# Second layer's shared experts as 12 transposed dense units, with the weights split during the first layer and the routing tables late in TensorE's order

## The chip, the core and the metric

The kernel runs on one core of one Trainium2 chip. Its time is the device time of one execution in microseconds; the median of three runs of the kernel before is 563.62 us (563.01 to 565.44). The engines are named TensorE (PE, with its weight loads as PEld), VectorE (DVE), ScalarE (ACT), GpSimd (POOL) and SyncE (SP, which here only issues transfers).

## The reference

The input `x` is 8 batches of 128 tokens with 256 features (1024 tokens), in float32. Two layers follow; each adds a mixing step over time and then a mixture-of-experts step:

```python
x = x + conv_mixing(layernorm(x), ctx)          # layer 0: 16 heads, long convolution
x = x + moe0(layernorm(x))                      # 16 experts, top 6, shared expert of 352 hidden
x = x + wkv(layernorm(x), ctx)                  # layer 1: recurrence over 128 steps
x = x + moe1(layernorm(x))                      # below
```

The change is in the last of them:

```python
x  = w_norm * (inp * rsqrt(mean(inp * inp) + eps))
probs = softmax(x @ w_router)                   # 32 experts
w_topk, sel = top_k(probs, 4)                   # at most 128 tokens per expert are kept
for e in range(32):                             # on the gathered rows of each expert
    y[e] = (silu(buf[e] @ w_gate[e]) * (buf[e] @ w_up[e])) @ w_down[e]      # 256 -> 176 -> 256
out = sum over the 4 choices of w_topk * y
sh  = (silu(x @ sw_gate) * (x @ sw_up)) @ sw_down                           # 256 -> 704 -> 256
out = out + sigmoid(x @ w_shared_gate) * sh
return inp + out
```

The shared expert works on all 1024 tokens and has 704 hidden columns.

## The kernel before

Four blocks follow each other, each with one instruction stream for every engine; waits between engines are semaphores. They are the convolution (to about 70 us), the first layer's experts (about 72 to 300 us), the recurrence (300 to 346 us) and the second layer's experts (346 us to the end).

Exact float32 products are made from two-pass operands. A value is rounded to the type fp32r on ScalarE (the "high" part), and the remainder is the difference of the two, on VectorE or GpSimd (the "low" part). A product is high*high + high*low + low*high: three matmuls.

**First layer's experts** (lines 405 to 728). Shared and routed hidden columns are laid side by side and cut into 25 chunks of 128 columns. A chunk with one half of the tokens (512) is a unit, so there are 50 units. The product is transposed: hidden columns stand on the partitions, tokens are the free axis. A unit has 12 matmuls of 512 tokens for gate and up (L681), a silu on ScalarE (L537), the multiplication on VectorE (L585), rounding of the hidden values (L543), their remainder (L592), and 12 matmuls of 256 output columns (L694) that accumulate over all chunks in PSUM. TensorE runs unit n's gate and up, then the down projection of unit n-2.

**Second layer's experts** (function `routed`, L732 on). It begins with a layer norm on VectorE (L164 into `XG`), an RMS norm (L1079 into `XN`), transposes on TensorE (L177) and two copies of each quarter on ScalarE (L186 plain, L189 rounded). During this the four slices of the shared weights are rounded on ScalarE (L962) and GpSimd makes their remainders (L902). Then come 32 shared units: token tile i of 128 tokens by slice u of 176 hidden columns. In each TensorE does 6 matmuls of 352 columns (L1369), ScalarE a silu and a copy of the up part (L975, L1012), GpSimd the multiplication (L912), TensorE two transposes (L1398), ScalarE their copy (L981), and TensorE the down projection in plain float32 (L1405, shown as four rows). A finished token tile is scaled by its sigmoid on ScalarE (L950) and added to `X` by GpSimd (L896).

The routing runs beside these units on VectorE without a shared unit's work between: maximum and exponent, `choose` and selection, positions in each expert's queue, and for each of the four choices a one-hot matrix (L1165 to L1202). TensorE multiplies them into the tables of source rows: counts at unit 7 (L1333), the four table steps at units 11 to 14 (L1341). `tables_ok` then lets GpSimd gather. The first seven gathers (L877) are issued from unit 18 on, between multiplications.

**The expert stage** has one tile for each of the 32 experts, 128 gathered rows each. For tile j GpSimd gathers tile j+7 and then scatters result j (L883). TensorE transposes the rows of tile j+1 (L1350), transposes the hidden values of j-2, does gate and up of j and the down projection of j-2; ScalarE rounds rows and weights, VectorE makes remainders (L1251, L1243) and hidden values (L1261). SyncE loads the weights of two experts (704 KB) as soon as the remainders of those in the same slots are made. At the end the scattered results are read back choice by choice and added to `X`, which is stored.

## Time and profile before

| | |
|---|---|
| median of three runs | 563.62 us |
| the profiled execution, its own time | 564.14 us |
| its span, first to last instruction | 562.1 us |
| mean granted TensorE clock | 0.919 |
| busy: PE / PEld / DVE / ACT / POOL | 81% / 67% / 55% / 41% / 41% |
| first layer's experts | about 72 to 300 us |
| recurrence | 300 to 346 us |
| second layer: from its start to the first shared matmul | 346.2 to 363.45 us |
| second layer: the 32 shared units | 363.45 to 442.13 us |
| second layer: expert tiles and the sums | 442.13 to 562.1 us |

The 2.0 us between span and time lie outside the first and last instruction. A share of the whole span says little here, because the stages have different limits; so the rows below are cut by stage. In a row of the timeline the first number is the start in us from the span's start, the second the length; where several instructions are merged, the length runs from the first start to the last end. The granted clock is in parts of TensorE's full clock.

### The profile page before, as it was taken

The numbers are of one execution on the slowest core, as the hardware profiler recorded it, in microseconds if no ns is written. First come the engines' busy times: TensorE is split into PE (matmuls) and PEld (weight loads), VectorE is DVE, ScalarE is ACT, GpSimd is POOL, SyncE is SP. The second block draws the span as 40 slices with busy tenths as digits, with TensorE's granted clock in tenths as the row PEclk, the third lists the DMA queues.
The fourth block names the chain that finished last, engine by engine and source line by source line (L and its number), as shares of the span: only waits on it lengthen the run. The fifth ranks groups of instructions, "written<-read, shape, count | busy, mean of one in ns | idle before, by whom it ended". The sixth has DMA issues, their size and how long they took to land. (4 is left out here: it accounts for less than half of the span.)

```text
span 562.1 us, 7187 instructions
## 1 busy us (share of the span) xinstructions
PE 455.5 (81%) x2412; PEld 378.2 (67%) x2412; DVE 310.7 (55%) x548; ACT 232.1 (41%) x479; POOL 229.5 (41%) x217
## 2 busy tenths in 40 slices
PE   0899549999999999999994572399999997788920
PEld 0544348888888888888884231389999786687810
DVE  4799974634444444444437888849510274554516
ACT  1310064523434334333333753454354585676710
POOL 3499430024332332323320001363256277767535
PEclk9999859999999999999997777689999998988965
DMA  8700020095324423422004810200021077978574
GB/s 304 268 6 0 1 57 2 6 241 152 123 76 130 122 81 127 130 78 66 37 1 187 290 28 1 75 1 2 1 80 38 1 240 243 298 242 275 161 242 165
DMA packets 23584, 64.35 MB, mean 114 GB/s; under 512 B 3598, under 2 KB 10903, under 8 KB 22500
## 3 DMA queue, kind: packets, MB, share of 16 engines
q1 hardware_dynamic: 19611, 55.58, 31.2%
q0 software_dynamic: 3072, 8.12, 4.5%
q8 instruction: 19, 0.31, 0.2%
q10 hardware_dynamic: 864, 0.19, 0.2%
q14 instruction: 18, 0.14, 0.1%
HBM read 53.60 MB, written 10.55 MB: 114 GB/s over the span
## 5 line engine op out<-in xcount | busy, mean ns | idle before, releaser
L517 POOL TENSOR_TENSOR SGW<-SGF,CWB 128x512 f32<-128x512 f32 x44 | 60.2, 1368 | 147.5 <-ACT SGF L537 117.0
L681 PE MATMUL PS<-XHI,WHI 128*128 128x512 f32 x200 | 78.9, 394 | 1.4 <-DVE HF L585 1.0
L681 PE MATMUL PS<-XLO,WHI 128*128 128x512 f32 x200 | 78.4, 392 | 0.0
L681 PE MATMUL PS<-XHI,WLO 128*128 128x512 f32 x200 | 77.9, 389 | 0.0
L543 ACT ACTIVATE HHI<-HF 128x512 fp32r<-128x512 f32 x50 | 31.6, 632 | 111.1 <-DVE HF L585 69.6
L585 DVE TENSOR_TENSOR HF<-SGW,PS 128x512 f32<-128x512 f32 x44 | 30.3, 688 | 73.2 <-POOL SGW L517 73.2
L694 PE MATMUL PS<-WHI,HLO 128*128 128x256 f32 x200 | 56.6, 283 | 0.0
L694 PE MATMUL PS<-WLO,HHI 128*128 128x256 f32 x200 | 56.6, 283 | 0.0
L694 PE MATMUL PS<-WHI,HHI 128*128 128x256 f32 x200 | 56.5, 283 | 0.0
L592 DVE TENSOR_TENSOR HLO<-HF,HHI 128x512 fp32r<-128x512 f32 x50 | 34.6, 692 | 32.8 <-ACT HHI L543 32.1
L177 PE MATMUL PS<-IDENT,XN 128*128 128x128 f32 x48 | 10.8, 417 | 41.9 <-DVEq L168 26.7
L883 POOL DMA_INDIRECT y_rows<-Y,DST x32 | 35.1, 1096 | 22.8 <-ACT Y L1023 13.5
L681 PEld LDWEIGHTS PS<-XHI,WHI 128*128 128x128 f32 x200 | 37.8, 189 | 8.5 <-issue 2.0
L681 PEld LDWEIGHTS PS<-XHI,WLO 128*128 128x128 f32 x200 | 37.6, 188 | 8.3
L681 PEld LDWEIGHTS PS<-XLO,WHI 128*128 128x128 f32 x200 | 37.9, 189 | 6.1
L1251 DVE TENSOR_TENSOR XGL<-PS,XGH 128x256 fp32r<-128x256 f32 x32 | 13.6, 425 | 50.5 <-ACT XGH L998 49.3
L694 PEld LDWEIGHTS PS<-WHI,HHI 128*128 128x128 f32 x200 | 38.2, 191 | 2.0 <-DVE HLO L592 0.2
L694 PEld LDWEIGHTS PS<-WLO,HHI 128*128 128x128 f32 x200 | 38.2, 191 | 1.8
L177 PEld LDWEIGHTS PS<-IDENT,XN 128*128 128x128 f32 x48 | 9.6, 224 | 42.7 <-issue 16.1
L694 PEld LDWEIGHTS PS<-WHI,HLO 128*128 128x128 f32 x200 | 38.2, 191 | 0.0
L912 POOL TENSOR_TENSOR HID<-SG,UP 128x176 f32<-128x176 f32 x32 | 19.0, 595 | 46.8 <-ACT UP L1012 46.6
L877 POOL DMA_INDIRECT XG<-xn_rows,SRC x32 | 34.4, 1075 | 8.6 <-issue 6.9
(219 smaller groups left out, 1043.8 us busy)
## 6 DMA issues: line engine op xcount, KB each, us to landing
W<-in_w SPq DMA_DIRECT2D x24, 704.0 KB, 5.2
WRAW<-in_wall SPq DMA_DIRECT2D x25, 384.0 KB, 4.4
CWB<-cw_rows SPq DMA_DIRECT2D x8, 512.0 KB, 4.0
y_rows<-ZR SPq DMA_DIRECT2D x8, 512.0 KB, 5.4
TOEP<-in_toep SPq DMA_DIRECT2D x4, 512.0 KB, 10.6
CWB<-cw_rows SPq DMA_DIRECT2D x4, 448.0 KB, 3.8
CWB<-cw_rows SPq DMA_DIRECT2D x4, 384.0 KB, 3.8
SW<-in_sw SPq DMA_DIRECT2D x1, 1408.0 KB
```

What stands on the lines that cost most here:

```text
L177: last = nc.tensor.transpose(PS[:, 4 + n, j * P:(j + 1) * P], XN[:, b, k * P:(k + 1) * P], IDENT[:, :])
L517: nc.gpsimd.tensor_tensor(SGW[:, n % 2, :], SGF[:, n % 2, :], CWB[:, y % CWR, h * HT:(h + 1) * HT], ALU.mult).then_inc(f_weighted, 1)
L543: nc.scalar.activation(HHI[:, n % 3, :], HF[:, n % 2, :], ACT.Copy).then_inc(f_hhi, 1)
L585: nc.vector.tensor_tensor(HF[:, n % 2, :], factor[:, n % 2, :], PS[:, b_up + n % 2, :], ALU.mult).then_inc(f_hid, 1)
L592: nc.vector.tensor_tensor(HLO[:, n % 3, :], HF[:, n % 2, :], HHI[:, n % 3, :].bitcast(F32), ALU.subtract).then_inc(f_hlo, 1)
L681: last = nc.tensor.matmul(PS[:, bank, :], w[:, n // 2 % WCH, at:at + P], a[:, k, tokens(n), :].rearrange("p b t -> p (b t)"), start=(m == ...
L694: last = nc.tensor.matmul(out_, a[:, n % 3, t * P:(t + 1) * P], w[:, n // 2 % WCH, KT * 2 * P:], start=(c == 0 and t % 2 == 0 and m == 0), ...
L877: nc.gpsimd.indirect_dma_start(XG[:, j % GR, :], None, xn_dram[L], bass.IndirectOffsetOnAxis(ap=SRC[:, j:j + 1], axis=0)).then_inc(gathere ...
L883: nc.gpsimd.indirect_dma_start(y_dram[L], bass.IndirectOffsetOnAxis(ap=DST[:, j:j + 1], axis=0), Y[:, j % RING, :], None, bounds_check=K * ...
L912: nc.gpsimd.tensor_tensor(HID[:, n % 2, :], SG[:, n % 2, :], UP[:, n % 2, :], ALU.mult).then_inc(hid, 1)
L1251: nc.vector.tensor_tensor(XGL[:, s_, :, :], PS[:, b_tx + s_, 0:C].rearrange("p (k t) -> p k t", k=KT), XGH[:, s_, :, :].bitcast(F32), ALU. ...
```

## The change

The shared expert of the second layer takes the first layer's form. Its 704 hidden columns are padded to 6 chunks of 128. A chunk by one half of the tokens is a unit, so 12 units stand in place of 32, and the hidden values need no transposes. Its weights come as one array, `swall`, of the first layer's chunk layout (2304 KB in one transfer, in place of 1408 KB and 704 KB), and they are rounded and split during the first layer's units 29 to 41: six roundings on ScalarE, six remainders on VectorE. The work at the start of the second layer's experts that did this (L962, L902) is gone. The multiplication of silu and up, GpSimd's before, is VectorE's, and so is the addition of the shared result to `X`, now with the sigmoid in the same instruction. GpSimd keeps only eight additions of the normalized input, the gathers and the scatters. Queue counts stand ahead of unit 5 on TensorE, the four table steps ahead of units 8 to 11; on VectorE the four one-hots follow the hidden values of units 5 to 8. All gathers come after the tables. In the recurrence two buffers share memory with others (`TT` is `STEP`, `YF` is `BELOW`). The function `routed`, which served both layers, is written out for the second layer alone; its expert tiles keep their order.

```diff
@@ first layer, ScalarE and VectorE
+                    if n % 2 and n // 2 in range(14, 14 + NSC):
+                        if n // 2 == 14:
+                            act.wait_ge(loaded_shared, 16)
+                        nc.scalar.activation(SWHI[:, n // 2 - 14, :], SWRAW[:, n // 2 - 14, :],
+                                             ACT.Copy).then_inc(sw_hi, 1)
...
+                    if n % 2 and n // 2 in range(15, 15 + NSC):
+                        c = n // 2 - 15
+                        dve.wait_ge(sw_hi, c + 1)
+                        nc.vector.tensor_tensor(SWLO[:, c, :], SWRAW[:, c, :], SWHI[:, c, :].bitcast(F32),
+                                                ALU.subtract).then_inc(sw_lo, 1)
@@ second layer, GpSimd
-                        for u in range(SU):
-                            gp.wait_ge(sw_hi, u + 1)
-                            nc.gpsimd.tensor_tensor(SW1L[:, u, :, :], SW1[:, u, :, :],
-                                                    SW1H[:, u, :, :].bitcast(F32), ALU.subtract).then_inc(sw_lo, 1)
...
+                for h in range(2):
+                    gp.wait_ge(d_xlo, 2 * h + 2)
+                    gp.wait_ge(d_inp, h + 1)
+                    for i in range(4 * h, 4 * h + 4):
+                        nc.gpsimd.tensor_tensor(X[:, i, :], X[:, i, :], XG[:, i, :], ALU.add).then_inc(d_plain, 1)
+                gp.wait_ge(tables_ok, 1)
+                gp.wait_ge(d_rows, 16)
+                gp.wait_ge(d_plain, NB)
+                for j in range(GR - 1):
+                    gather(j)
@@ second layer, VectorE
+                def add_shared(h):
+                    dve.wait_ge(s_down, (h + 1) * NSC)
+                    dve.wait_ge(d_plain, 4 * h + 4)
+                    for i in range(4 * h, 4 * h + 4):
+                        nc.vector.scalar_tensor_tensor(X[:, i, :], PS[:, b_acc + i // 2 % 2, i % 2 * C:(i % 2 + 1) * C],
+                                                       SIG[:, i:i + 1], X[:, i, :], ALU.mult,
+                                                       ALU.add).then_inc(s_added, 1)
...
+                for n in range(NS):
+                    if n >= 1:
+                        shared_rest(n - 1)
+                    if n == NS - 1:
+                        tables_out()
+                    shared_hidden(n)
+                    if n == 1:
+                        largest()
+                    if n == 2:
+                        choose()
+                    if n == 3:
+                        select()
+                    if n == 4:
+                        positions()
+                    if n == NSC + 1:
+                        add_shared(0)
+                    if 5 <= n < 5 + K1:
+                        one_hots(n - 5)
+                    if n >= NS - WAHEAD:
+                        weights_rest(n - NS + WAHEAD)
+                shared_rest(NS - 1)
+                rows_rest(0)
+                for j in range(NT1):
+                    if j + 1 < NT1:
+                        rows_rest(j + 1)
+                    if j == 1:
+                        add_shared(1)
+                    hidden(j)
+                    if j + WAHEAD < NT1:
+                        weights_rest(j + WAHEAD)
@@ second layer, TensorE
+                def shared_gate_up(n):
+                    h, c = n // NSC, n % NSC
+                    pe.wait_ge(d_xlo, 2 * h + 2 if n else 4)
+                    if n >= 2:
+                        pe.wait_ge(s_silu, n - 1)
+                        pe.wait_ge(s_hid, n - 1)
...
+                for n in range(NS):
+                    if n == 5:
+                        queue_counts()
+                    if n >= NS - K1:
+                        tables(n - NS + K1)
+                    shared_gate_up(n)
+                    if n == 1:
+                        router()
+                    if n >= 2:
+                        shared_down(n - 2)
+                shared_down(NS - 2)
+                pe.wait_ge(tables_ok, 1)
+                rows_t(0)
+                shared_down(NS - 1)
+                for j in range(NT1):
+                    if j + 1 < NT1:
+                        rows_t(j + 1)
+                    if j >= 2:
+                        hidden_t(j - 2)
+                    gate_up(j)
+                    if j >= 2:
+                        down(j - 2)
```

GpSimd, start of the second layer's experts, before (L902 are the weights' remainders, L912 the multiplications, L918 the additions of the normalized input) and after:

```order
52 L902 TENSOR_TENSOR SW1L<-SW_1,SW1H 128x704 x4
53 L912 TENSOR_TENSOR HID<-SG,UP 128x176
54 L918 TENSOR_TENSOR X<-X,XG 128x256 x2
55 L912 TENSOR_TENSOR HID<-SG,UP 128x176
56 L918 TENSOR_TENSOR X<-X,XG 128x256 x2
```

```order
51 L1048 UNCONDITIONAL_BRANCH
52 L1069 TENSOR_TENSOR X<-X,XG 128x256 x8
53 L1054 DMA XG<-xn_rows,SRC 128x256 x8
54 L1060 DMA y_rows<-Y,DST 4096x256
55 L1054 DMA XG<-xn_rows,SRC 128x256
```

The four remainders and all multiplications are gone from GpSimd; eight gathers stand in one row behind the additions.

VectorE, from the tables to the first expert tile, before (L1233 to L1237 write the tables out, L1243 are remainders of expert weights, L1251 of gathered rows, L1261 hidden values) and after (L1290 to L1294, L1300, L1305, L1313; L1205 and L1212 are the shared units' hidden values and their remainders, L1219 the addition of the shared result):

```order
364 L1233 COPY WS<-PS 128x32
365 L1234 TENSOR_SCALAR DZ<-PS 128x32
366 L1235 SCALAR_TENSOR_TENSOR DF<-PS,DZ 128x32
367 L1236 CAST DST<-DF 128x32
368 L1237 TENSOR_SCALAR SRC<-DST 128x32
369 L1238 ISA
370 L1243 TENSOR_TENSOR W1L<-W_1,W1H 128x704 x2
371 L1251 TENSOR_TENSOR XGL<-PS,XGH 128x256 x2
372 L1261 TENSOR_TENSOR HID<-SG,PS 128x176
```

```order
396 L1293 CAST DST<-DF 128x32
397 L1294 TENSOR_SCALAR SRC<-DST 128x32
398 L1295 ISA
399 L1205 TENSOR_TENSOR HF<-SGF,PS 128x512
400 L1300 TENSOR_TENSOR W1L<-W_1,W1H 128x704
401 L1212 TENSOR_TENSOR HLO<-HF,HHI 128x512
402 L1305 TENSOR_TENSOR XGL<-PS,XGH 128x256 x2
403 L1313 TENSOR_TENSOR HID<-SG,PS 128x176
404 L1300 TENSOR_TENSOR W1L<-W_1,W1H 128x704
405 L1305 TENSOR_TENSOR XGL<-PS,XGH 128x256
406 L1219 SCALAR_TENSOR_TENSOR X<-PS,SIG,X 128x256 x4
407 L1313 TENSOR_TENSOR HID<-SG,PS 128x176
```

The tables now come one unit ahead of the last shared hidden values, and four additions stand inside the second expert tile.

TensorE, the first expert tiles after (L1418 transposes rows, L1431 is gate and up, L1440 transposes hidden values, L1453 is the down projection, L1408 the last of the shared down projections):

```order
1575 L1408 MATMUL PS<-SWHI,HLO 128x256
1576 L1418 MATMUL PS<-IDENT,XG 128x128 x2
1577 L1431 MATMUL PS<-W1H,XGH 128x352 x2
1578 L1431 MATMUL PS<-W1L,XGH 128x352 x2
1579 L1431 MATMUL PS<-W1H,XGL 128x352 x2
1580 L1418 MATMUL PS<-IDENT,XG 128x128 x2
1581 L1431 MATMUL PS<-W1H,XGH 128x352 x2
1582 L1431 MATMUL PS<-W1L,XGH 128x352 x2
1583 L1431 MATMUL PS<-W1H,XGL 128x352 x2
1584 L1418 MATMUL PS<-IDENT,XG 128x128 x2
1585 L1440 MATMUL PS<-IDENT,HID 88x128 x2
```

Between the first two tiles' gate and up products there are only row transposes now; before, a transpose of hidden values and a shared down projection stood there too.

## Rows read from the trace of the kernel before

**Rows 1.** Windows by stage, second layer; columns as in the first line.
```profile
core 0: us, PE busy (x) PEld busy (x) DVE busy (x) ACT busy (x) POOL busy (x), PEclk, DMA share, GB/s
346.20:363.45 17.25, 3.43 (x17) 3.06 (x17) 14.32 (x31) 8.00 (x15) 6.91 (x4) 0.55 0.13 43
363.45:442.13 78.68, 77.74 (x479) 71.82 (x479) 29.43 (x63) 37.37 (x112) 36.92 (x54) 0.98 0.09 26
451.25:540.50 89.25, 73.17 (x407) 64.78 (x405) 45.48 (x84) 57.80 (x144) 61.41 (x56) 0.94 0.76 239
```

**Rows 2.** Chain of waits, shared stage: start us, length us, what.
```profile
365.65 3.90 PE PS L1321 x32
...
381.82 0.43 PE PS L1333 x2
...
382.69 0.22 PE PS L1398 x2
...
384.73 0.22 PE PS L1398 x2
...
390.90 1.73 PE PS L1341 x16
```

**Rows 3.** Timeline of TensorE, one unit of the first layer: start us, us, what.
```profile
126.36 0.40 PE L681 MATMUL PS<-XHI,WHI 128*128 128x512 f32 x1
...
130.54 0.40 PE L681 MATMUL PS<-XHI,WHI 128*128 128x512 f32 x1
```

**Rows 4.** Timeline of VectorE and GpSimd: two normalizations, and GpSimd beside the second.
```profile
302.58 2.80 DVE L164 TENSOR_SCALAR XN<-X,MV,RSTD 128x256 f32<-128x256 f32 x8
...
348.57 8.08 DVE L164 TENSOR_SCALAR XG<-X,MV,RSTD 128x256 f32<-128x256 f32 x8
...
349.59 6.91 POOL L902 TENSOR_TENSOR SW1L<-SW,SW1H 128x704 fp32r<-128x704 f32 x4 [47.34 <-ACT SW1H L962]
```

**Rows 5.** Timeline: transposes ahead of both layers' units, and the last remainder in the first.
```profile
77.37 3.68 PE L177 MATMUL PS<-IDENT,XN 128*128 128x128 f32 x16 [10.59 <-DVEq L168]
...
358.71 3.43 PE L177 MATMUL PS<-IDENT,XN 128*128 128x128 f32 x16 [15.22 <-DVEq L1083]
...
82.59 0.69 DVE L645 TENSOR_TENSOR XLO<-PS,XHI 128x512 fp32r<-128x512 f32 x1 [0.29 <-ACT XNT L554]
```

**Rows 6.** Window with the lowest granted clock in the shared stage.
```profile
369.50:372.70 3.20, 3.20 (x14) 2.95 (x13) 0.85 (x2) 1.26 (x4) 0.40 (x2) 0.61 0.00 0
```

**Rows 7.** Timeline of VectorE, the router and the tables, first and last of each part.
```profile
374.15 0.42 DVE L1096 TENSOR_REDUCE MX<-EX 128x8 f32<-128x256 f32 x1 [3.67 <-ACT SIG L968]
...
377.07 0.95 DVE L1112 TENSOR_TENSOR EQ<-PR,M 128x256 f32<-128x256 f32 x1
...
381.31 0.69 DVE L1125 TENSOR_TENSOR_SCAN RK<-RES,SEL 128x256 f32<-128x256 f32 x1
382.72 0.42 DVE L1128 COPY TOT<-PS 128x256 f32<-128x256 f32 x1 [0.73 <-PE PS L1334]
...
389.24 1.22 DVE L1202 TENSOR_TENSOR OHA<-IOTA,CK 128x1024 f32<-128x1024 f32 x1
...
404.05 0.19 DVE L1233 COPY WS<-PS 128x32 f32<-128x32 f32 x1 [3.80 <-PE PS L1341]
```

**Rows 8.** Start of the expert stage: chain, GpSimd, gather instructions, transfers to landing.
```profile
442.13 1.24 PE PS L1369 x6
...
447.79 1.24 PE PS L1369 x6
...
451.25 1.02 POOL L883 DMA_INDIRECT y_rows<-Y,DST  x1 [2.31 <-ACT Y L1023]
...
L877 POOL DMA_INDIRECT XG<-xn_rows,SRC x32: 971/977/1572, 415.5 to 522.1; - x32
...
XG<-xn_rows,SRC POOLq DMA_INDIRECT x7, 2.9
...
XG<-xn_rows,SRC POOLq DMA_INDIRECT x25, 6.2
```

More of the change, by code:

```diff
@@ L28 @@
 FH = F // 2
-E0, K0, SU0 = 16, 6, 2
-E1, K1, SU1 = 32, 4, 4
+E0, K0 = 16, 6
+E1, K1 = 32, 4
+FS1 = 704
+NSC = 6
 NCH = 25
@@ L61, in done @@
         return self.n
-class Layer:
-    def __init__(self, number, experts, choices, slices, tiles):
-        self.number, self.experts, self.choices, self.slices, self.tiles = number, experts, choices, slices, tiles
 def build(nc, x, ctx_t, toep, d_skip, gate0, wall, decay, first, norm_w,
-          gate1, w1_1, w2_1, sw1_1, sw2_1, out):
+          gate1, w1_1, w2_1, swall, out):
     stack = ExitStack()
@@ L85, in build @@
         XNT = sb("XNT", [P, KT, NB, P])
-        SW1_1 = sb("SW1_1", [P, SU1, KT, 2 * F])
-        SW2_1 = sb("SW2_1", [FH, SU1, 2, C])
+        SWHI = sb("SWHI", [P, NSC, WCOL], F32R)
+        SWLO = sb("SWLO", [P, NSC, WCOL], F32R)
         GATE0 = sb("GATE0", [P, KT, E0])
@@ L662, in _ @@
                 v_sync()
+                dve.wait_ge(sw_lo, NSC)
             @block.tensor
@@ L1693, in _ @@
                 tokens_out(1)
-        lay1 = Layer(number=1, experts=E1, choices=K1, slices=SU1, tiles=NT1)
-        lay1.looped = False
-        lay1.wait_weights = lambda pe: None
-        lay1.counts_at, lay1.tables_at, lay1.gathers_at = 7, (11, 12, 13, 14), 18
-        lay1.expert_of = lambda pe, eti, j: None
-        lay1.ring_w1, lay1.w1, lay1.shared = ring_w1, W1_1, (SW1_1, SW2_1)
-        def load_rest(sp, w_lo, dn, ns):
-            def load_down(q):
-                sp.wait_ge(dn, ns + 4 * q - WR2 + 4)
-                s4 = 4 * q % WR2
-                sp.dma_start(W2_1[:, s4:s4 + 4, :, :],
-                             w2_1[:, 4 * q:4 * q + 4, :, :]).then_inc(ring_w2[s4 // 4], 16)
-            for g in range(WR // 2, E1 // 2):
-                sp.wait_ge(w_lo, 2 * g - WR + 2)
-                s2 = 2 * g % WR
-                sp.dma_start(W1_1[:, s2:s2 + 2, :, :], w1_1[:, 2 * g:2 * g + 2, :, :]).then_inc(ring_w1[s2 // 2], 16)
-                if g % 2 and g // 2 >= WR2 // 4:
-                    load_down(g // 2)
@@ L1718, in build, with wait_choice @@
-        lay1.load_rest = load_rest
-        def down1(pe, j, e):
-            q = j // 4
-            pe.wait_ge(ring_w2[q % 2], 16 * (q // 2 + 1))
-            return lambda k: W2_1[:, j % WR2, k, :]
-        lay1.down_weights = down1
-        routed(lay1)
+        def wait_choice(eng, k):
+            if k < K1 - 2:
+                eng.wait_ge(back_first, 16 * (K1 - 2))
+            else:
+                eng.wait_ge(back_next, 16)
+        d_var = sem("d_var"); d_std = sem("d_std"); d_ms = sem("d_ms"); d_msr = sem("d_msr"); d_inp = sem("d_inp")
@@ new lines, in build @@
+        d_xn = sem("d_xn"); d_tp = sem("d_tp"); d_xnt = sem("d_xnt"); d_xlo = sem("d_xlo"); d_rows = sem("d_rows")
+        d_logit = sem("d_logit"); d_shifted = sem("d_shifted"); d_exp = sem("d_exp"); d_sel = sem("d_sel")
+        d_counts = sem("d_counts"); d_onehot = sem("d_onehot"); d_table = sem("d_table"); tables_ok = sem("tables_ok")
+        s_gate = sem("s_gate"); s_up = sem("s_up"); s_silu = sem("s_silu"); s_hid = sem("s_hid")
+        s_hhi = sem("s_hid_hi"); s_hlo = sem("s_hid_lo"); s_down = sem("s_down"); s_added = sem("s_added")
@@ new lines, in build @@
+        d_plain = sem("d_plain")
+        gathered = [sem(f"gathered{i}") for i in range(GR)]
+        scattered = [sem(f"scattered{i}") for i in range(RING)]
+        tx = sem("tx"); xgh = sem("xg_hi"); xgl = sem("xg_lo"); gu = sem("gu"); silu = sem("silu")
+        hidx = sem("hid_experts"); ta = sem("ta"); at = sem("at"); dn = sem("dn"); yout = sem("yout")
+        w_hi = sem("w_hi"); w_lo = sem("w_lo"); stored = sem("stored")
+        back_first = sem("back_first"); back_next = sem("back_next")
@@ L1780, with shared_chunks @@
     }
-    s1 = np.stack([g["L1_ffn_sw_gate"].reshape(C, SU1, F), g["L1_ffn_sw_up"].reshape(C, SU1, F)], 2)
-    a["sw1_1"] = rows_first(s1.transpose(1, 0, 2, 3).reshape(SU1, C, 2 * F))
-    a["sw2_1"] = halves(g["L1_ffn_sw_down"].reshape(SU1, F, C))
+    def shared_chunks(gate, up, down):
+        pad = [(0, NSC * P - FS1), (0, 0)]
+        both = np.stack([np.pad(gate.T, pad), np.pad(up.T, pad)]).reshape(2, NSC, P, KT, P).transpose(4, 1, 3, 0, 2)
+        rows = np.pad(down, pad).reshape(NSC, P, C).transpose(1, 0, 2)
+        return np.concatenate([both.reshape(P, NSC, KT * 2 * P), rows], 2)
+    a["swall"] = shared_chunks(g["L1_ffn_sw_gate"], g["L1_ffn_sw_up"], g["L1_ffn_sw_down"])
     nc = bacc.Bacc("TRN2", target_bir_lowering=False, num_devices=1)
```

1048 lines of the change are left out of this document (393 added, 655 removed).

## The prediction

> **What bounds the kernel now.** I read the windows by stage first, because a share of the whole span mixes stages with different limits. From 363.45 to 442.13 us, the 32 shared units, TensorE is busy 77.74 of 78.68 us at a granted clock of 0.98; no other engine reaches half of the stage [rows 1]. There a removed TensorE cycle is a removed cycle of the end. Ahead of it, from 346.20 to 363.45, VectorE is busy 14.32 of 17.25 us and TensorE almost idle: a chain of normalizations and transposes. In the expert stage TensorE is busy 73.17 of 89.25 us, the DMA engines 0.76 of the time, and the rest is waiting for gathered rows [rows 1]. The change leaves that stage's loop as it is and only changes how it is entered.
>
> Second view: the chain of waits, which in the shared stage is TensorE alone. From one unit's hidden transposes at 382.69 to the next at 384.73 are 2.04 us; the router costs 3.90, the two count products 0.43 each, one table step 1.73 [rows 2]. Third view: the timeline, for what the new form costs. The first layer already runs it: from one unit's first matmul at 126.36 to the next at 130.54 are 4.18 us, with silu, rounding and remainder all hidden [rows 3].
>
> **The change, part by part.** All times are of the profiled execution: 562.1 us of span, 564.14 us of time. The median is 563.62, 0.5 lower.
>
> *Start of the stage.* Eight normalizations took 2.80 us in the recurrence's block and 8.08 us here, with the same shape. What differs is GpSimd, which works on its four weight remainders from 349.59 for 6.91 us [rows 4]. Those are gone. XN, the transposes and everything else wait for this chain, so the full difference counts: 8.08 - 2.80 = **-5.3 us**. The Trainium skill ("SBUF — State Buffer", "Who interferes with whom") calls the VectorE/GpSimd port pair an exclusive lock, taken by a tensor_scalar in its two-port mode, which fits these two rows.
>
> *First matmul.* Before, it waited for the plain copies only: 363.45 - 358.71 = 4.74 us after the transposes began. Now unit 0 waits for all four remainders. In the first layer, with the same steps, the fourth ended 82.59 + 0.69 - 77.37 = 5.91 us after its transposes began [rows 5], with the start some 6.0. That is **+1.2 us**. GpSimd's additions of the normalized input now fall beside the last two remainders. The nearest row is a 256-column comparison at 0.95 us where its like takes 0.42 [rows 7], some 0.5 each, so at most +1.0 more. I take 0. The same section of the Trainium skill says that an instruction with one SBUF input does not contend with GpSimd; these read PSUM and one SBUF tile, so by that rule too the addition is 0.
>
> *Shared stage.* Before 442.13 - 363.45 = 78.7 us, up to the first expert tile's gate and up. After, at full clock: 12 units x 4.18 = 50.2; router 3.9; counts 2 x 0.43 = 0.9; tables 4 x 1.73 = 6.9; two row transposes, about 0.5 (two hidden transposes took 0.22 [rows 2]). Sum 62.4. To that come waits for VectorE, which I walked unit by unit. Its router parts are choosing (374.15 to 378.02, 3.9 us), selecting (to 382.00, 4.0) and positions with the first one-hot (382.72 to 390.46, 7.7) [rows 7]; each unit adds a hidden value and a remainder, some 1.4. Together, with four one-hots of about 2.9 and everything else, VectorE has some 45 us of work in 62, so it isn't the bound, but it is late at two places. Selecting stands behind unit 3's hidden value, and TensorE wants the counts at unit 5: I get about 0.8 us of wait. The first down projection of the second half waits for the addition of the first half's result, which stands behind unit 7's hidden value: 0.5 us. Between down and next unit the table steps find their one-hots ready, because those are made three units earlier. So 63.7 us, **-15.0 us**. Bounds: 0 wait, or about 1 us at six of the router's pieces.
>
> *Cover of the gathers.* Before, seven gathers were issued from 415 us on, more than 20 us ahead of need. Now they follow the tables. After the last table step VectorE writes the tables in five small operations of about 0.19 [rows 7], GpSimd issues a gather (0.98 us [rows 8]) and it lands 2.9 us later, if the queues are empty as they were there [rows 8]: about 5 us. TensorE has one gate and up and two downs meanwhile, 4.18 + a third of 4.18 = 5.6. The first gather is just hidden. Later ones come 1.3 us apart, against two rows in quick succession, and from the second on a 704 KB weight load starts beside them; in the expert stage gathers took 6.2 us [rows 8]. I take +0.7, bounds 0 and 6.2 - 2.9 = +3.3.
>
> *Entry into the expert stage.* Before, the third tile's gate and up began 447.79 - 442.13 = 5.66 us after the first [rows 8], because the last two shared down projections, their transposes and the last shared result stood between. Now only row transposes do, and the path of tile 2 is transposes, rounding, remainder: about 3.3 us. With the late gathers 4.0, so **-1.7 us**. VectorE's four additions in tile 1 (4 x about 0.45) delay hidden values that TensorE wants two tiles later, and cost nothing unless gathers are late too.
>
> *From the first scatter on* (451.25 [rows 8]) nothing is changed: one gather and one scatter alternate on GpSimd and the stage runs at its own pace. I take 0, with +/-2 us for another phase against the weight loads.
>
> *Clock.* Between 369.50 and 372.70 it was 0.61 with TensorE never idle [rows 6]; the levels are 1.2 and 2.4 GHz. What stood before that was the router and 15 us without a matmul. The same comes again with other work in it. At 0.98 of the stage it is part of the before, and my sum for after is at full clock, so I add 3.20 x 0.39 = **+1.2 us**; bounds 0 and, if the first 10 us of units run at the lower level, +5.
>
> *First layer and load.* Six roundings and six remainders go into units of 4.18 us in which a rounding and a remainder of the same size are made every second unit already; the other two engines' work per unit is below 3 us, and TensorE waits for none of it. 0, at most +1. The weight load is 200 KB larger, at about 20 us, for use some 180 us later: 0. The recurrence's shared buffers add no wait.
>
> Sum: -5.3 + 1.2 - 15.0 - 1.7 + 1.2 = -19.6. 564.14 - 19.6 = 544.5, and 0.5 lower for the median: **544.1 us**, -3.5%.
>
> **The rivals.**
> 1. *Late gathers.* For: gathers take 6.2 us in company, and GpSimd's issue of one ranges from 971 to 1572 ns [rows 8]. Seven issues of 1.5 instead of 1.0 make the last one 3.5 us later. VectorE's two-input remainders run beside them, where before it was nearly idle. The Trainium skill ("SBUF — State Buffer", "SBUF: two separate sides") warns that a DMA issued by GpSimd can seem blocked while VectorE holds the port in a two-port mode. Against: the gathers are wanted at 2.26 us steps in the end. Price: 3.3 + 3.5 = 6.8 less the 0.7 counted, so 550 us.
> 2. *VectorE or the clock holds the dense units.* Six waits of 1 us in place of 1.3, and half clock for some 4 us more: 4.7 + 2 = 551. For: in unit 4 VectorE has 7.7 us of positions and one-hot near it, and the lower clock did appear in this stage [rows 6, 7]. Against: 4.18 per unit with everything hidden in 200 us of the first layer [rows 3].
> 3. *Slower than before.* TensorE runs the dense stage at 1.2 GHz. A stage of 62.4 us would then take 125, and the time would be 544 + 61 = 605. It decides from 19.6 us of full-speed work done at half clock on, a third of the stage. For: rows 6. Against: TensorE is not idle between units, and in the 68 us after that window and in the whole first layer the clock stayed up; the stage before had 0.98 in spite of the fall [rows 1].
> 4. *The gain is given back in the expert stage.* That stage has a pace of its own (89.25 us for what TensorE does in 73.17 [rows 1]), but it begins when the tables are ready, and nothing in it depends on the absolute time. Entering in worse phase with the loads costs 3 to 4 us: 548. All of it given back would need 19 us of new waits, for which I find no row.
>
> **How the numbers follow.** Forecast 0.6 (own range 540 to 547.5); rival 1 0.14, rival 2 0.1, rival 4 0.06; rival 3 0.03; gain larger than all bounds, below 540, 0.04; gain gone altogether 0.03. Low end: no waits, no late gather, no lower clock and better phase, 544.1 - 1.3 - 0.7 - 1.2 - 1 = 540. High end takes in rivals 1, 2 and 4: 552. Anything within 0.5% of 563.6 (2.8 us, about what a measurement can tell) needs 17 us of mistake. Faster 0.94, same 0.02, slower 0.04.
>
> **What would show it.** Right: the eight normalizations of the second layer's experts take about 2.8 us; the first unit's matmul stands about 6 us after the transposes; 4.2 us per shared unit at clock 1.00; one TensorE wait below 1 us at the counts; the first expert tile's gate and up about 64 us after the first unit, at about 423 us of the span; third tile about 4 us later; then 111 us from the first scatter to the end. Wrong: TensorE waiting at the row transposes for gathers longer than 2 us at tiles 0 to 3 (rival 1); waits for VectorE at several units, or a window at 0.5 (2, 3); more than 114 us from the first scatter on (4).

## The result and the profile after

Measured side by side, the changed kernel took 548.67 us (median of 4 runs, 548.30 to 549.48) and the kernel before 564.53 (4 runs, 563.01 to 566.45). The ratio is 0.972 with a 95% interval of 0.970 to 0.974. The forecast was 544.1 with a range of 540 to 552: the sign came and about four fifths of the gain, and the time lies in the range. It lies outside the narrower range of 540 to 547.5 that the prediction had given to its own sum, in the part that was added for the rivals. The same kernel, timed again on another chip, took 549.06 (6 runs, ratio 0.973).

The profiled execution took 549.48 us, its span 547.6, at a mean granted clock of 0.916 (before 0.919). Its windows by stage, in the columns of [rows 1]: the start of the stage, the shared units up to the first expert gate-up, the entry up to the first scatter, and as long a stretch of the expert stage as there.

```profile
347.58:360.78 13.20, 3.68 (x17) 3.14 (x17) 10.59 (x34) 6.49 (x12) 1.93 (x3) 0.50 0.24 81
360.78:427.80 67.02, 67.02 (x393) 59.33 (x394) 41.82 (x90) 19.87 (x32) 8.64 (x11) 0.93 0.05 14
427.80:435.20 7.40, 6.47 (x40) 5.48 (x39) 6.13 (x14) 5.33 (x13) 2.98 (x5) 1.00 0.47 137
435.20:524.45 89.25, 74.58 (x407) 65.85 (x405) 45.45 (x84) 57.89 (x144) 60.27 (x55) 0.92 0.75 235
```

The shared stage took 67.02 us instead of 78.68 and TensorE is busy in all of it: not one wait. But its granted clock is 0.93 where before it was 0.98 [rows 1]. The two kernels' stretches side by side, before and after, in us:

| stretch | before | after | difference | forecast |
|---|---|---|---|---|
| start of the second layer's expert stage, on the span's axis | 346.19 | 347.58 | +1.4 | 0 |
| up to the first shared unit | 17.26 | 13.20 | -4.1 | -4.1 |
| shared stage, up to the first expert gate-up | 78.68 | 67.02 | -11.7 | -13.8 |
| from there to the first scatter | 9.12 | 7.40 | -1.7 | -1.7 |
| from the first scatter to the end | 110.85 | 112.4 | +1.6 | 0 |
| sum | | | -14.5 | -19.6 |

The clock loss is visible in the chain of waits (start, duration, what) and in the windows (the third number from the right is the granted clock). First the chain of the changed kernel at the first three units, then the windows of the same stretch.

```profile
360.78 8.46 PE PS L1395 x24
369.24 3.49 PE PS L1365 x32
372.73 4.42 PE PS L1395 x12
377.15 1.41 PE PS L1408 x12
```

```profile
360.70:365.00 4.30, 4.22 (x10) 3.36 (x11) 0.02 (x1) 1.20 (x2) 3.70 (x6) 0.50 0.00 0
365.00:369.20 4.20, 4.20 (x17) 3.32 (x17) 1.38 (x2) 1.23 (x2) 0.00 (x0) 0.82 0.00 0
369.20:372.70 3.50, 3.50 (x34) 3.50 (x33) 0.69 (x1) 1.91 (x2) 0.00 (x0) 1.00 0.00 0
372.70:377.20 4.50, 4.50 (x15) 3.55 (x15) 1.46 (x4) 2.37 (x4) 0.00 (x0) 0.62 0.00 0
377.20:427.80 50.60, 50.60 (x325) 45.61 (x324) 38.29 (x84) 13.24 (x22) 5.01 (x5) 1.00 0.06 18
```

L1395 is a unit's gate and up (12 products, 2.80 us at full clock), L1365 the router, L1408 a unit's down. The first two units took 8.46 us instead of 5.60 and the unit behind the router 4.42 instead of 2.80: 4.5 us of low clock, 0.50 in the first window, against the 1.2 of the forecast. From 377.20 on the clock is 1.00 and a unit costs 2.80 + 1.41, or 2.85 + 1.42 beside the table steps.

The start of the stage, in VectorE's timeline of the changed kernel (start, duration, engine, line, operation; it answers [rows 4]):

```profile
349.96 2.80 DVE L160 TENSOR_SCALAR XG<-X,MV,RSTD 128x256 f32<-128x256 f32 x8
...
353.04 3.38 DVE L1189 SCALAR_TENSOR_TENSOR XN<-XG,RSTD,NORM_W 128x256 f32<-128x256 f32 x8
```

### The profile page after: what moved, and what is told of

Its sections match the earlier page's. It is cut to its first block and busy times, and to the rows that moved or that the text cites. A ratio compares the mean times of both kernels' runs of the same rounds, so it can differ in the third digit from the quotient of the medians.

```text
span 547.6 us, 6784 instructions
## 1 busy us (share of the span) xinstructions
PE 444.8 (81%) x2316; PEld 364.7 (67%) x2316; DVE 325.1 (59%) x588; ACT 217.2 (40%) x401; POOL 197.5 (36%) x173
## 5 line engine op out<-in xcount | busy, mean ns | idle before, releaser
L297 POOL TENSOR_TENSOR KV<-CT 128x1024 f32<-128x1024 f32 x16 | 30.8, 1943 | 16.6 <-PE PS L398 9.1
L1453 PE MATMUL PS<-W,AT 88*128 88x256 f32 x128 | 35.4, 401 | 1.7 <-ACT AT L1123 1.2
L1300 DVE TENSOR_TENSOR W1L<-W,W1H 128x704 fp32r<-128x704 f32 x32 | 28.5, 891 | 12.1 <-ACT W1H L1133 12.1
```

What stands on the lines that cost most here:

```text
L297: nc.gpsimd.tensor_tensor(KV[:, h % KVR, :, :, :], c.rearrange("p n (i o) -> p n i o", o=1).broadcast_to([P, KT * NB, HD, HD]), c.rearrang ...
L1300: nc.vector.tensor_tensor(W1L[:, e % WR, :, :], W1_1[:, e % WR, :, :], W1H[:, e % WR, :, :].bitcast(F32), ALU.subtract).then_inc(w_lo, 1)
L1453: last = nc.tensor.matmul(PS[:, b_dn + j % 2, 0:C], AT[:, j % 2, k, :], W2_1[:, j % WR2, k, :], start=(k == 0), stop=(k == 1))
```

## The experiments

All are the changed kernel with one edit (e11 has two, e12 a third on top of them), except one that starts from the kernel before. Times are medians; a ratio is against the kernel before on the same chip, whose medians were 564.3, 565.0 and 564.5 in the three groups of runs. Twelve profiles of kernels whose first layer is the same (or nearly) give a yardstick for noise: VectorE's step ahead of the normalizations began between 346.44 and 348.27 us, and from the first expert gate-up to the end of the span were 117.7 to 121.6 us.

**The kernel again (c1).** No edit.

> The changed kernel itself, on this chip, as the measure for the runs beside it. 548.7 us, within 1.5 us. In the profile the unit behind the router takes either 2.9 or 4.4 us: the kernel with late one-hots had the same instructions up to there as the changed kernel and took 2.89 where the other took 4.42.

549.06 us, ratio 0.973 (0.969 to 0.976). This profile started the stage 1.1 us earlier than the first one did (346.54 against 347.61), and its first two units took 7.42 us instead of 8.46, with the same instructions:

```profile
359.70 7.42 PE PS L1395 x24
...
370.61 4.42 PE PS L1395 x12
```

So most of the "+1.4" in the table is the spread between executions, and the clock's part has a spread of its own: 15.3 us here from the first unit to the first down, 16.4 in the first profile.

**Twice the splitting in the first layer (e10).**

```diff
-    nc.scalar.activation(SWHI[...], SWRAW[...], ACT.Copy).then_inc(sw_hi, 1)
+    for again in range(2):
+        act.wait_ge(sw_hi, 2 * (n // 2 - 14) + again)
+        nc.scalar.activation(SWHI[...], SWRAW[...], ACT.Copy).then_inc(sw_hi, 1)
     # and the remainder on VectorE likewise
```

> The changed kernel with each of the six roundings and six remainders of the shared weights in the first layer done twice. Theory A: in the first layer they stand where TensorE is the bound and cost nothing, once or twice: the time of the changed kernel beside it, within 0.7 us. Theory B: they hold the first layer's units; the changed kernel's second stage began 1.4 us later than before's, and with as much again it begins 1.4 us later still: 550.

547.94 us, ratio 0.971 (0.969 to 0.974). With the roundings and remainders doubled (5.1 more us of ScalarE, 5.8 of VectorE) the stage began at 346.67, the third earliest of the twelve. No cost of the splitting shows.

**GpSimd kept busy beside the normalizations (e3).** Four two-input subtractions of 704 columns, as the kernel before had them; their results go unused.

```diff
+    gp.wait_ge(d_ms, 1)
+    for u in range(4):
+        nc.gpsimd.tensor_tensor(Y[...][:, 0:704], SWHI[:, u, 0:704], SWLO[:, u, 0:704], ALU.subtract)
```

> The changed kernel with four two-input subtractions of 128x704 put back on GpSimd beside the eight normalizations (their results are used by nobody). Port theory: the normalizations take about 8 us in place of 2.80 and the time rises by 5.0 to 5.5 us, to 554. Rival (the normalizations were slow for another reason, as their operands or the end of the recurrence): they stay at 2.8 us and the time at 548.7.

553.78 us, ratio 0.984 (0.980 to 0.988). The two timelines, VectorE and GpSimd, of this kernel:

```profile
348.79 8.29 DVE L160 TENSOR_SCALAR XG<-X,MV,RSTD 128x256 f32<-128x256 f32 x8
...
357.36 3.38 DVE L1194 SCALAR_TENSOR_TENSOR XN<-XG,RSTD,NORM_W 128x256 f32<-128x256 f32 x8
```

```profile
348.89 7.07 POOL L1067 TENSOR_TENSOR Y<-SWHI,SWLO 128x704 f32<-128x704 f32 x4 [46.98 <-DVEq L1189]
```

8.29 us where 2.80 stood, +5.5: the 8.08 of before [rows 4] is back, with none of the old weights' work, and the time rose by 5.1 us as expected. GpSimd's four subtractions beside the normalizations are the cause; whether their reading or their writing does it was not separated.

**The kernel before, with its remainders moved behind the normalizations (e4).**

```diff
     if L == 1:
+        gp.wait_ge(h_ok, 2)
         for u in range(SU):
             gp.wait_ge(sw_hi, u + 1)
```

> The kernel before with one edit: GpSimd starts the four weight remainders when the eight normalizations are done. Port theory: the normalizations take 2.8 us, and the time falls by about 5 us (at most 1 us of it lost where the remainders run beside the two-input RMS products), ratio 0.991 to 0.992. Then a third of the change's gain is not of the dense form at all. Rival: no more than 1 us, because the remainders are now late for the first units.

565.11 us, ratio 1.002 (1.000 to 1.004): nothing won, a miss for the expected 5 us. The timelines of VectorE and GpSimd of this kernel:

```profile
349.30 2.80 DVE L164 TENSOR_SCALAR XG<-X,MV,RSTD 128x256 f32<-128x256 f32 x8
...
352.38 8.95 DVE L1080 SCALAR_TENSOR_TENSOR XN<-XG,RSTD,NORM_W 128x256 f32<-128x256 f32 x8
```

```profile
352.25 7.09 POOL L903 TENSOR_TENSOR SW1L<-SW,SW1H 128x704 fp32r<-128x704 f32 x4 [49.82 <-DVEq L168]
```

The normalizations took 2.80 us as expected, and the next step of VectorE, which reads two tiles of SBUF, took 8.95 instead of 3.38. The stall moved one step down the same chain. The Trainium skill ("SBUF — State Buffer", "Who interferes with whom") says that a VectorE instruction with two SBUF inputs contends with a GpSimd instruction that reads SBUF; this trace agrees, with +5.57 us beside 7.09 us of GpSimd. The other reason that was named, remainders too late for the first units, did not hold: they ended at 359.34, and the first unit at 364.47 waited for ScalarE's copies. So moving GpSimd's work behind the first step alone does not win the 5.3 us; taking it out of this stretch, as the change does, wins them. Moving it behind both steps was not run.

This kernel shows one thing more. TensorE has the same instructions as in the kernel before, and its first 12 products took 3.89 us instead of 2.21, because it came into them at the low clock:

```profile
364.50:367.00 2.50, 2.50 (x9) 2.50 (x10) 1.23 (x1) 2.06 (x4) 0.00 (x0) 0.50 0.36 122
```

**TensorE led in ahead of the transposes (e1).**

```diff
+    for m in range(18):
+        nc.tensor.matmul(PS[:, 0, :], SWHI[:, 0, 0:P], SWHI[:, 0, 0:512], start=True, stop=True)
     to_features(pe, d_xn, d_tp)
```

> The changed kernel with 18 added 512-column matmuls on TensorE into an unused bank, in the 7 us in which it waits for the second layer's normalizations. Clock theory (the 3.3 us that my sum missed are the lower clock in the first unit and a half, 8.46 us in place of 5.56, and in the unit behind the router, 4.42 in place of 2.80): the first two units take about 5.6 us and the time falls by 2.9 to 4.5 us, to 544 to 546. Rival (the first units are slow for another reason, as their operands or late remainders): the first two units still take 8.4 us and the time is 548.7 or above.

548.71 us, ratio 0.974 (0.970 to 0.978): a miss. Windows of this kernel, for the 18 products, the transposes with the pause behind them, the first two units, the router, and the unit behind it:

```profile
347.90:355.10 7.20, 6.99 (x18) 5.18 (x18) 6.21 (x27) 1.67 (x3) 0.00 (x0) 0.61 0.01 2
355.10:360.61 5.51, 2.19 (x17) 1.72 (x17) 4.38 (x8) 4.79 (x9) 1.93 (x3) 0.98 0.54 181
360.61:367.90 7.29, 7.29 (x27) 5.84 (x27) 1.38 (x2) 2.35 (x4) 3.58 (x6) 0.78 0.02 7
367.90:371.99 4.09, 4.09 (x34) 4.09 (x33) 0.69 (x1) 1.91 (x2) 0.00 (x0) 0.83 0.00 0
371.99:377.27 5.28, 5.28 (x13) 4.12 (x14) 1.45 (x3) 2.36 (x4) 0.00 (x0) 0.50 0.02 5
```

The clock rose with the leading products and was 0.98 over the 5.51 us that followed, of which TensorE was busy only 2.19; then it fell again, to 0.78 in the first two units. What these gained (1.2 us) the router and the unit behind it lost (0.6 and 0.9).

**The router ahead of unit 0 (e2).** The call of the router moves from behind unit 1 to ahead of unit 0, where it waits for the plain copies only.

> The changed kernel with the router's 33-column products ahead of the first shared unit, not behind the second. Theory that the fall of the clock behind the router comes from the thin products themselves: the fall (3.2 us at half clock) moves with them, and all of the first three units run near half clock or the fall vanishes in the cold start, so at most 1.6 us is won, plus 0.7 us because the router starts before the last remainder: 546.5 to 548. Rival (the fall comes a fixed while after work resumes, whatever is run): it stays near 373 us and only the 0.7 us is won.

549.17 us (546.43 to 553.61), ratio 0.977 (0.971 to 0.983): above the 546.5 to 548 that was expected, with a wide spread. The router took 7.04 us instead of 3.49, all at 0.50, and the first two units 7.06 at a mean of 0.80, so its head start was eaten; and the chain then ran through VectorE's router steps to the counts. There was no second fall: from 369.50 on the clock stayed at 1.00, also near 373 us, where the rival of this run had it.

**The router's products spread among those of units 0 and 1 (e9).**

```diff
     last = nc.tensor.matmul(PS[:, bank, :], w[...], a[...], ...)
+    if n < 2 and m < 4:
+        router(8 * n + 4 * side + m)      # one product of the sixteen
```

> The changed kernel, with the router's sixteen products issued one by one between the products of units 0 and 1 instead of in one piece behind unit 1. Theory A: the clock falls behind the router because the router's narrow products are all that TensorE does there for 3.5 us; spread among products of 512 columns they don't let it fall, so units 0 and 1 with the router take about 8.5 + 3.5 = 12 us as now, unit 2 takes 2.8 instead of 4.4 us, and the time is 547.1 (0.3% below the changed kernel's 548.7). Theory B: the second fall follows on the rise whatever stands there; the total from the first unit to the first down product stays 16.4 us and the time 548.7, with 0.7 us either way. A granted clock of 1.00 in the 4 us behind unit 1 decides for A.

554.15 us, ratio 0.981 (0.978 to 0.983): 5 us slower than the changed kernel, which neither theory had. Windows of this kernel, first the two units with the router in them, then the third:

```profile
361.10:377.52 16.42, 16.42 (x55) 14.31 (x56) 1.38 (x2) 2.35 (x4) 3.58 (x6) 0.50 0.00 0
377.52:382.39 4.87, 4.87 (x17) 3.89 (x17) 2.04 (x4) 3.05 (x5) 0.00 (x0) 0.67 0.00 0
```

For 16.42 us TensorE was never idle and the clock stayed at 0.50, the lower level. The router's products have 33 columns beside the units' 512. With them mixed in the clock did not rise until they were over; from 382.39 on the units ran at 1.00 and there was no second fall. Both theories missed: mixing did not keep the clock up, and from the first unit to the first down product were 21.3 us instead of 16.4. What it is in the mixed products that goes with the low clock stays open.

**TensorE kept at work until unit 0 (e12).** On top of e11 below (early tables): the 18 products, and 10 more behind the transposes, so that the pause ahead of unit 0 is filled.

> The kernel of the run before with 18 products of 512 columns ahead of the transposes and 10 more behind them, so that TensorE works until the first dense unit can start (their results go unused). Theory A: the pauses of TensorE ahead of the first unit brought the clock down again when only the transposes were led in; with them filled it stays at 2.4 GHz, the first two units take 5.7 instead of 8.5 us, and with the router and the unit behind it 12.0 instead of 16.4 (or 14.8 where the second fall is absent): 3 to 4.5 us below the run before, 543.5 to 545. Theory B: the clock of this stretch isn't in the hands of what stands ahead of it; it falls somewhere in it all the same, and the 10 products cost up to 2 us where they run at 1.2 GHz: between 0 and 2 us above the run before.

547.39 us, ratio 0.968 (0.964 to 0.972). One of its six executions took 1168.54 us and is outside the interval; the trace is of another execution and can't explain it. The other five took 544.25 to 550.38. The chain of this kernel at the same place, and windows from the pause on:

```profile
360.98 5.87 PE PS L1403 x24
366.85 3.49 PE PS L1373 x32
370.34 2.89 PE PS L1403 x12
```

```profile
355.40:360.98 5.58, 4.50 (x26) 3.48 (x26) 4.43 (x8) 4.79 (x9) 1.93 (x3) 1.00 0.53 178
360.98:366.85 5.87, 5.87 (x27) 4.78 (x27) 1.38 (x2) 2.36 (x4) 3.66 (x6) 1.00 0.03 9
366.85:370.34 3.49, 3.49 (x33) 3.49 (x33) 0.69 (x1) 1.91 (x2) 0.00 (x0) 1.00 0.00 0
370.34:373.23 2.89, 2.89 (x15) 2.34 (x15) 1.45 (x3) 1.91 (x4) 0.00 (x0) 1.00 0.02 6
```

The clock stays at 1.00 through all of it: 12.25 us from the first unit to the first down instead of 16.4 (c1: 15.3). From the first unit to the first expert gate-up were 63.64 us, against 66.0 (c1) to 67.8 (e11) with the falls. In the pause TensorE was busy 4.50 of 5.58 us where e1 had 2.19 of 5.51. The Trainium skill ("TensorE: Matmul & The Clock Gate", "What's actually happening") puts it as "the default state is throttled, and activity releases the throttle": these two kernels agree, with 1.00 in the first two units where the pause was filled and 0.78 where it was not. In e9 the clock stayed at 0.50 although TensorE was never idle. The gain at the end is less sure than in the stage: 1.7 us below c1 and 2.1 below e11 on the same chip, where 3 to 4.5 below e11 were expected, with intervals that overlap. In the profile the stage behind the first gate-up was the longest of all (121.6 us, e11 118.1).

**Seven units in each half (e5).** The last slice of the weights is used twice, so the output is another one; the run counts for its time alone.

```diff
-    w[:, c, col:col + P]
+    w[:, min(c, NSC - 1), col:col + P]      # the last slice used twice; n runs over 14
```

> The changed kernel with seven units in each half instead of six (the sixth slice of the weights is used twice, so the shared experts' part of the output is another one); two more dense units in all. Theory A: TensorE sets the pace of the dense stage, so each unit costs its gate, up and down products, 2.8 + 1.4 = 4.2 us, and the time is 548.7 + 8.4 = 557.1 us. Theory B: VectorE, which has more than half of its time filled there, or ScalarE sets a part of the pace; then it is 558.5 or more and TensorE has waits at the steps of the tables. Below 556 would mean that the wait for the gathers and the entry of the expert stage take a part back.

554.26 us, ratio 0.980 (0.977 to 0.983). In the profile the first expert gate-up came 75.55 us after the first unit, against 67.02: +8.5 for two units, as theory A has it. TensorE had no wait at the tables. The median rose by 5.6 only (552.73 to 556.80). The profiled execution took 7.3 more than the first profiled one; its stage behind the first gate-up was 1.1 us shorter. Why the others are lower still is open.

**The four table steps one unit earlier on TensorE (e6).**

```diff
-    if n >= NS - K1:
-        tables(n - NS + K1)
+    if NS - K1 - 1 <= n < NS - 1:
+        tables(n - NS + K1 + 1)      # and the lists are read out one unit earlier
```

> The changed kernel with the four table steps one unit earlier in TensorE's order (units 7 to 10 instead of 8 to 11), so that the list of rows is ready one unit earlier. Theory A: their place costs nothing as it is: the only thing behind the list of rows that TensorE still waits for is the third gather (0.5 us), so the time falls by at most that: 548.2 to 548.7. Theory B (late in TensorE's order has a reason): the one-hots end within 0.4 us of the starts of units 7 to 10, so TensorE waits up to 0.5 us at each of the four, 2 us in sum, and the time is 549 to 551.

546.62 us, ratio 0.967 (0.965 to 0.970), 2 us below the changed kernel's time elsewhere and below what either theory had. The profile is of the slowest of its five executions (549.50; the others 546.13 to 546.67) and shows no such gain: the third gather's wait of 0.50 us is gone, but tile 2's products wait 0.70 us for their remainder instead; the first table step waits 0.43 us and takes 2.00 instead of 1.73, and from the first unit to the first expert gate-up were 67.8 us, more than the 67.0 of the change.

**Early tables, and the second half's result added in tile 0 (e11).** As e6; besides, VectorE's four additions stand in the experts' tile 0 instead of tile 1.

> The changed kernel with the table steps one unit earlier on TensorE and the second half of the shared output added in tile 0 of the experts instead of tile 1. Theory A: both waits that they stand for are small (0.4 us of TensorE for the second half's accumulators, 0.5 for the third gather, less 0.7 lost at the first early table): 0.2 to 0.8 us below the changed kernel's time beside it. Theory B: the 546.6 us that the early tables alone showed on another chip against 548.7 is a real gain of 2 us, of the gathers standing 6 us earlier; then this run is 2 us or more below the changed kernel beside it.

549.46 us, ratio 0.974 (0.971 to 0.976), beside 549.06 for the change itself. The 2 us of e6 did not come again; but this kernel has a second edit, and e6 by itself was run only once, so what they were stays open. The earlier additions cost more than they saved: the remainder of tile 2's rows stood behind them. The chain of this kernel at the entry:

```profile
427.71 0.97 PE PS L1435 x6
...
429.31 1.65 DVE X L1219 x4
430.96 0.55 DVE W1L L1300
...
431.68 0.43 DVE XGL L1305
...
432.15 1.24 PE PS L1435 x6
433.39 0.86 PE PS L1457 x4
```

The first expert down product came 5.68 us after the first gate-up, against 432.77 - 427.80 = 4.97 in the change.

**The one-hots two units later on VectorE (e7).**

```diff
-    if 5 <= n < 5 + K1:
-        one_hots(n - 5)
+    if 7 <= n < 7 + K1:
+        one_hots(n - 7)
```

> The changed kernel with the four one-hot steps two units later in VectorE's order (with units 7 to 10 instead of 5 to 8), TensorE's order as it is. Theory A (early in VectorE's order matters): the one-hots then end about 8 us later, 404.9 to 419.3 us on the changed kernel's axis, against table steps at 400.5 to 418.5: TensorE waits some 4 us at the first and about 1 us at each of the others, and part of this is the time that the list of rows comes late; the time is 552 to 556. Theory B: the order has slack of two units and nothing changes: 548 to 549.5.

566.51 us, ratio 1.002 (1.000 to 1.004): the whole gain of the change gone, 17.8 us where theory A had 3 to 7. TensorE's timeline of this kernel, the four table steps, with the idle time before each in brackets:

```profile
403.51 3.12 PE L1381 MATMUL PS<-OHB,OHA 128*128 128x64 f32 x16 [4.53 <-DVEq L1286]
415.07 2.00 PE L1381 MATMUL PS<-OHB,OHA 128*128 128x64 f32 x16 [2.13 <-DVEq L1286]
423.48 2.65 PE L1381 MATMUL PS<-OHB,OHA 128*128 128x64 f32 x16 [2.13 <-DVEq L1286]
433.47 2.43 PE L1381 MATMUL PS<-OHB,OHA 128*128 128x64 f32 x16 [2.15 <-DVEq L1286]
```

10.9 us are waits: table k stands ahead of unit k + 8, its one-hot behind the hidden value of unit k + 7, which waits for that unit's products. Behind the first wait and the third the clock fell, behind the second it stayed up, as windows from those table steps on show; behind the fourth the unit took 3.99 us again:

```profile
403.00:407.00 4.00, 3.49 (x18) 3.40 (x19) 1.09 (x2) 0.00 (x0) 0.00 (x0) 0.64 0.01 4
415.00:420.00 5.00, 4.93 (x31) 4.39 (x32) 0.73 (x2) 0.60 (x1) 0.00 (x0) 1.00 0.00 0
423.50:427.00 3.50, 3.50 (x19) 3.31 (x20) 0.67 (x1) 0.00 (x0) 0.00 (x0) 0.66 0.00 0
```

The table steps took 10.2 us instead of 6.9, the units' gate and up behind them 4.91, 2.87, 3.80 and 3.99 instead of 2.85: 3.3 + 4.2 us more. 10.9 + 7.5 = 18.4; less 1.5 because this profile happened to have no fall behind the router, that is the 16.9 us by which the first gate-up came later (83.87 against 67.02). Each us of wait on TensorE cost 1.7 here, taken over all four.

That missing fall is itself a finding: up to there e7 has the same instructions as the change. The chain of this kernel:

```profile
369.22 3.49 PE PS L1365 x32
372.71 2.89 PE PS L1395 x12
```

## Why the prediction was right, and which step missed

*Start of the stage, -5.3.* Right: 8.08 to 2.80 [rows 4], and e3 brings 8.29 back by four GpSimd subtractions alone. What I had not seen is that the stall belongs to two steps of the chain, not to one; e4 moved it to the other.

*First matmul, +1.2.* Right: 5.96 us after the transposes, forecast 6.0. The additions of GpSimd beside the remainders cost nothing (0.69 us for each remainder there).

*Clock, +1.2: the step that failed.* It measured +4.5 (2.9 in the first two units, 1.6 behind the router), near the upper bound of +5 that I had put down, and +3.4 in c1. I took the fall of the kernel before [rows 6] as one event that would come again. It is two. TensorE came into the units from a pause of 2.28 us behind the transposes at 0.50; in the profile of before, its units began when the clock was up already, as the window on its first units shows:

```profile
363.45:365.65 2.20, 2.20 (x15) 2.20 (x15) 1.23 (x1) 2.17 (x4) 0.00 (x0) 1.00 0.43 143
```

That the new order is the reason is not shown. e4 has TensorE's order of before and a pause of 1.06 us, and came into its units at 0.50 as well; c1 has the order of the change and took 1.0 us less. So a part of the 2.9 us may be of the execution and not of the change. And behind the router it falls a second time, or not, with the same instructions (4.4 us for the unit in six of the kernels that share the order, 2.9 in e3 and e7). e12 shows the price by removing it: 12.25 us instead of 16.4, and a shared stage of 63.64 us. That this is nearly the forecast's 63.7 is chance: 0.7 of it stands at the first early table step (0.43 of wait, 2.00 us instead of 1.73), and the forecast had 1.3 us of other waits.

*Shared stage, -15.0.* Its parts at full clock hold: 62.4 us of work forecast; 67.0 measured less 4.5 of clock is 62.5, with units 0.03 to 0.09 dearer each and the router 0.4 cheaper (3.49 for 3.9; the 3.90 of [rows 2] held low clock already, so that much of the clock was counted in the work). e5 gives 4.26 us a unit. The two waits for VectorE, 1.3 us, did not come, and so hid a part of the clock's miss. The selection that the counts need was ready at 384.61, the counts ran at 386.97, and e12, with the clock up, has no wait there either. A part of the slack is that choosing and selecting took 6.4 us of VectorE instead of 7.8: two comparisons took 0.42 each, where before they took 0.64 and 0.95 with GpSimd at work beside them (376.30 to 378.61). The walk through the units was too slow by more than that; where is open. The first line is of the kernel before, the others of the changed one:

```profile
376.50 0.64 DVE L1111 TENSOR_TENSOR GT<-PR,M 128x256 f32<-128x256 f32 x1
...
380.14 0.42 DVE L1239 TENSOR_TENSOR GT<-PR,M 128x256 f32<-128x256 f32 x1
380.48 0.42 DVE L1240 TENSOR_TENSOR EQ<-PR,M 128x256 f32<-128x256 f32 x1
```

*Gathers and entry, +0.7 - 1.7.* Right in sum: one wait of 0.50 us at the third tile's rows, the third gate-up 3.55 us behind the first (427.56 to 431.11 in the timeline) instead of 4.0, the first scatter 7.40 us after the first gate-up (before 9.12). The second wait, 0.43 us, is for VectorE's four additions, which the prediction had put at nothing unless the gathers were late. TensorE's timeline of the changed kernel, the two waits of the entry and the third gate-up between them:

```profile
429.26 0.44 PE L1418 MATMUL PS<-IDENT,XG 128*128 128x128 f32 x2 [0.50 <-DMA XG<-xn_rows,SRC]
...
431.11 0.59 PE L1431 MATMUL PS<-W1H,XGH 128*128 128x352 f32 x2
...
432.77 1.10 PE L1453 MATMUL PS<-W,AT 88*128 88x256 f32 x4 [0.43 <-DVE X L1219]
```

*From the first scatter on, 0 +/-2.* +1.6, inside the bound but worth a second look: it is as much as the entry gained. From the first expert gate-up to the end were 119.97 us before and 119.8 after, and TensorE waits for gathered rows 12.3 us before, 12.8 after. So in this pair of profiles the entry's 1.7 us was given back, which would be a small version of rival 4. But the twelve profiles spread over 3.9 us here, with a mean of 119.3, which is 0.7 below before: whether anything is given back is not shown. Rivals 1 and 3 did not show; the clock half of rival 2 did.

*First layer, 0.* Right as far as e10 can show. Most of the 1.4 us of later start is spread: VectorE's step ahead of the normalizations began at 346.23 in the kernel before, at 346.95 in e4, which has the same first layer, and at 346.44 to 348.27 in the twelve profiles, on average 347.26. A few tenths of a us may be real.

The sum again, from the measured terms: +1.4 - 4.1 - 11.7 - 1.7 + 1.6 = -14.5, against -19.6. The 5.1 us between are 3.3 of clock less 1.3 of waits that did not come and about 0.1 in the units' and the router's work, together 2.1; 1.4 of spread at the start; 1.6 behind the first scatter.

## What to carry to other kernels

Price a newly dense stretch of TensorE at the clock with which it is entered: look at what it does in the pause ahead of it and at short products inside, and allow for the fall twice. Before moving a GpSimd operation out of the way of a VectorE step, look whether the next step on the same chain reads two SBUF tiles; moving it then moves the stall. A late producer costs TensorE its wait and then the clock, here 1.7 times the wait, so leave slack between two orders written by hand: a one-hot one unit's place ahead of its table step made 10.9 us of waits (e7), two made 0.43 (e6), three none. Tables that stand earlier for the sake of the gathers showed no gain that came again (e6, e11).

## What the runs showed of the hardware that was not expected

- 16.42 us of TensorE without idle time at a granted clock of 0.50, with 33-column products among those of 512 columns (e9).
- The same instructions took 2.89 or 4.42 us behind the router, and 7.42 or 8.46 in the first two units, from one profile to the next; the kernel before's first 12 products took 2.21 or, in e4, 3.89. What decides between them stays open.
- A wait of TensorE of 2.13 us was followed by a clock of 1.00 once and of 0.66 once, in the same kernel (e7).
- Eight VectorE operations with two SBUF inputs went from 3.38 to 8.95 us beside 7.09 us of GpSimd subtractions (e4); eight with one SBUF tile as input from 2.80 to 8.29 beside 7.07 (e3).
